# A two-layer block with an LSTM: wider recurrent matmuls, products into unread columns, and an output stage without GpSimd

## What was changed

The state's tiles grow from 8 to 48 columns, 40 of them zeros, so each of the 20 recurrent matmuls adds zeros to the 40 columns behind its own; the cell's place in PSUM moves out of their way. At the end of each of the 128 steps two bf16 matmuls (`keep_clock`) add into columns that nobody reads: 224 columns each in the first 16 steps, 448 in the others. GpSimd's part of the output stage goes to VectorE, with the convolution's taps in fused form, and some slots of the chain move one forward. The last layer norm gets its inverse root by three Newton steps on four columns, spread by TensorE, and no longer by Ln and Exp over 512 columns with two table loads. The fusing matmuls come two steps later. Cut to its core:

```diff
--- before.py
+++ after.py
+WIDE = 6
...
-        hp = sb("hp", [128, 2, 2, B], F16)
+        hp = sb("hp", [128, 2, 2, WIDE * B], F16)
...
-            eng.wait_ge(pads, 7)
+            eng.memset(hp[:, :, :, :], 0.0).then_inc(pads, 1)
+            eng.wait_ge(pads, 8)
...
+        DENSE = 2
...
         def cell(c):
-            return PS[:, LB[c % 2], G4 * CHB:G4 * CHB + B]
+            return PS[:, LB[c % 2], (G4 + 1) * CHB:(G4 + 1) * CHB + B]
...
         def lstm_step(eng, t):
             c, s = divmod(t, CH)
-            def into(g):
-                return gates(c)[:, (s * G4 + g) * B:(s * G4 + g + 1) * B]
+            def into(g, wide=1):
+                at = (s * G4 + g) * B
+                return PS[:, LB[c % 2], at:at + wide * B]
...
-                            mm = eng.matmul(into(g), Wh3[:, i, g * 128:(g + 1) * 128],
+                            mm = eng.matmul(into(g, WIDE), Wh3[:, i, g * 128:(g + 1) * 128],
                                             hp[:, (t - 1) % 2, part, :], start=False, stop=True,
                                             skip_group_check=True)
...
+        def keep_clock(eng, c, t):
+            free = PS[:, LB[(c + 1) % 2], 288:512] if t < PT else PS[:, (c + 1) % 2, CHB:512]
+            for i in range(DENSE):
+                eng.matmul(free, w("identb"), pick32[:, 0:free.shape[1]], start=False, stop=True,
+                           skip_group_check=True)
...
                         last_pe(eng, t)
                         tail_at(tail_pe, eng, t)
+                        keep_clock(eng, c, t)
                 for t in range(T, T + AFTER):
                     tail_at(tail_pe, eng, t)
...
         def last_pe(eng, t):
-            elif 13 <= t < 17:
-                at = slice((t - 13) * 128, (t - 12) * 128)
+            elif t in (13, 14):
                 eng.wait_ge(k_sq, cb + 1)
-                mm = eng.matmul(PS[:, 7, at], meanw, sq[:, at], start=(t == 13), stop=True, skip_group_check=True)
+                for j in (2 * t - 26, 2 * t - 25):
+                    mm = eng.matmul(PS[:, 7, j:j + 1], sq[:, j * 128:(j + 1) * 128], meanw[:, 0:1], start=(j == 0),
+                                    stop=True, skip_group_check=True)
...
+            elif t in (19, 20):
+                eng.wait_ge(k_newton, 11)
+                for j in (2 * t - 38, 2 * t - 37):
+                    mm = eng.matmul(PS[:, 7, j * 128:(j + 1) * 128], rs4[:, j:j + 1].to_broadcast([128, 128]), ident,
+                                    start=(j == 0), stop=True, skip_group_check=True)
...
         def last_act(eng, t):
-            elif t == 17:
-                eng.wait_ge(k_var, cb + 1)
-                eng.preload_act_table_set("natural_log_exp_and_others")
-                eng.activation(sd[:, :], PS[:, 7, :], ACT.Ln, bias=eps[:, 0:1]).then_inc(k_rstd, 1)
-                eng.wait_ge(k_rstd, 2 * cb + 1)
-                eng.activation(sd[:, :], sd[:, :], ACT.Exp, scale=-0.5).then_inc(k_rstd, 1)
-                eng.preload_act_table_set("exp_and_others")
+            elif t == 16:
+                eng.wait_ge(k_newton, 2)
+                eng.activation(rs4[:, :], lf4[:, :], ACT.Exp, scale=-0.5 * LN2 / 2 ** 23, bias=eps[:, 1:2])\
+                   .then_inc(k_guess, 1)
...
         def last_dve(eng, t):
+            elif t == 15:
+                eng.wait_ge(k_var, cb + 1)
+                newton(1, eng.tensor_scalar(var4[:, :], PS[:, 7, 0:4], 1e-5, None, ALU.add))
+                newton(2, eng.tensor_copy(lf4[:, :], var4[:, :].bitcast(U32)))
+            elif t in (16, 17, 18):
+                n = 3 * (t - 16) + 2
+                eng.wait_ge(k_guess, 1)
+                newton(n + 1, eng.tensor_tensor(nt4[:, :], rs4[:, :], var4[:, :], ALU.mult))
+                newton(n + 2, eng.scalar_tensor_tensor(nt4[:, :], nt4[:, :], -0.5, rs4[:, :], ALU.mult, ALU.mult))
+                newton(n + 3, eng.scalar_tensor_tensor(rs4[:, :], nt4[:, :], 1.5, rs4[:, :], ALU.add, ALU.mult))
+            elif t in (20, 21):
+                at = slice((t - 20) * 256, (t - 19) * 256)
...
+                eng.tensor_tensor(ln_f[:, at], cen[:, at], PS[:, 7, at], ALU.mult).then_inc(k_nl, 1)
...
         def tail_dve(eng, p, k):
+            elif k == 3:
+                eng.wait_ge(t_v, p + 1)
+                eng.tensor_tensor(bt(kvs[i][:, :]), tb(kv[i][:, :]),
+                                  dinv[:, ts].unsqueeze(1).to_broadcast([128, B, PT]), ALU.mult).then_inc(t_kvs, 1)
...
+            elif k == 16:
+                eng.wait_ge(t_at, p + 1)
+                eng.tensor_tensor(x3[:, S], x2[:, S], at[i][:, :], ALU.add).then_inc(t_x3, 1)
...
+            elif k == 17:
+                if p == 0:
+                    eng.wait_ge(v_pad, 1)
+                eng.wait_ge(t_vv, p + 1)
+                src, by = tap(0)
+                conv(1, eng.tensor_scalar(cva[i][:, :], src, by, w("fcb"), ALU.mult, ALU.add))
+                src, by = tap(1)
+                conv(2, eng.scalar_tensor_tensor(cva[i][:, :], src, by, cva[i][:, :], ALU.mult, ALU.add))
...
             @block.gpsimd
             def _(eng):
-                for t in range(T + AFTER):
-                    if t == 18:
-                        normalise(eng, PASSES - 1)
-                    tail_at(tail_pool, eng, t)
+                eng.memset(vp[:, 0:PAD], 0.0).then_inc(v_pad, 1)
```

More of the change, by code:

```diff
@@ L878, in moe_act @@
             eng.activation(sgd[:, :], w("decay"), ACT.Sigmoid).then_inc(prep_act, 1)
-            eng.wait_ge(pads, 8)
+            eng.wait_ge(pads, 9)
             for j, (th, kind, i) in enumerate(units):
@@ L1446, in build @@
         stored = sem("stored")
+        var4, lf4, rs4, nt4 = (sb("last_" + n, [128, 4]) for n in ("var", "lf", "rs", "nt"))
+        k_newton, k_guess, k_spread, k_nl = (sem("last_" + n) for n in ("newton", "guess", "spread", "n"))
         AB4, AB5, AB6, AB7 = (PS[:, i, :] for i in (4, 5, 6, 7))
@@ L1467, in last_pe @@
                     mm.then_inc(k_o, 1)
-            elif 13 <= t < 17:
-                at = slice((t - 13) * 128, (t - 12) * 128)
+            elif t in (13, 14):
                 eng.wait_ge(k_sq, cb + 1)
-                mm = eng.matmul(PS[:, 7, at], meanw, sq[:, at], start=(t == 13), stop=True, skip_group_check=True)
-                if t == 16:
+                for j in (2 * t - 26, 2 * t - 25):
+                    mm = eng.matmul(PS[:, 7, j:j + 1], sq[:, j * 128:(j + 1) * 128], meanw[:, 0:1], start=(j == 0),
+                                    stop=True, skip_group_check=True)
+                if t == 14:
                     mm.then_inc(k_var, 1)
-            elif 20 <= t < 28:
-                j, i = divmod(t - 20, 2)
+            elif t in (19, 20):
[3 more added lines that the diff above has]
+                                    start=(j == 0), stop=True, skip_group_check=True)
+                if t == 20:
+                    mm.then_inc(k_spread, 1)
+            elif 22 <= t < 30:
+                j, i = divmod(t - 22, 2)
                 at = slice(j * 128, (j + 1) * 128)
-                eng.wait_ge(k_n, cb + 1)
+                eng.wait_ge(k_nl, 2)
                 mm = eng.matmul(PS[:, 7, at], WfG[:, i, :],
-                                ln_b[:, 2 * j:2 * j + 2, TH:] if i else ln_f[:, at], start=(t == 20), stop=(i == 1),
+                                ln_b[:, 2 * j:2 * j + 2, TH:] if i else ln_f[:, at], start=(t == 22), stop=(i == 1),
                                 skip_group_check=True)
-                if t == 27:
+                if t == 29:
                     mm.then_inc(k_fuse, 1)
@@ L1495, in last_act, with newton @@
                 eng.activation(cen[:, :], PS[:, 1, :], ACT.Copy).then_inc(k_cen, 1)
-            elif t == 17:
-                eng.wait_ge(k_var, cb + 1)
-                eng.preload_act_table_set("natural_log_exp_and_others")
-                eng.activation(sd[:, :], PS[:, 7, :], ACT.Ln, bias=eps[:, 0:1]).then_inc(k_rstd, 1)
-                eng.wait_ge(k_rstd, 2 * cb + 1)
-                eng.activation(sd[:, :], sd[:, :], ACT.Exp, scale=-0.5).then_inc(k_rstd, 1)
-                eng.preload_act_table_set("exp_and_others")
+            elif t == 16:
+                eng.wait_ge(k_newton, 2)
+                eng.activation(rs4[:, :], lf4[:, :], ACT.Exp, scale=-0.5 * LN2 / 2 ** 23, bias=eps[:, 1:2])\
+                   .then_inc(k_guess, 1)
         def last_dve(eng, t):
             cb = PASSES - 1
+            def newton(n, ins):
+                ins.then_inc(k_newton, 1)
+                eng.wait_ge(k_newton, n)
             if t == 0:
                 gated(eng, cb)
-            elif 28 <= t < 32:
-                j = t - 28
+            elif t == 15:
[10 more added lines that the diff above has]
+                at = slice((t - 20) * 256, (t - 19) * 256)
+                eng.wait_ge(k_spread, 1)
+                eng.wait_ge(k_cen, PASSES)
+                eng.wait_ge(k_fuse, 1)
```

(60 more changed lines are left out.)

## What the kernel has to compute

```python
x = x + mamba_both_ways(moe(x, cond))      # two directions, layer norm of each, one fusing product
x = x + ternary_ffn(tanh_rnn(x, cond))     # 128 steps in time
x = x + linear_attn(lstm(x, cond))         # 128 steps in time; cumulative sum, RMS norm
x = x + routed_mlp_and_conv(haar_gate(x))  # top 2 of 8, four are MLPs; causal convolution of 4 taps
# the LSTM:
def step(carry, xw_t):
    prev_h, prev_c = carry
    a = xw_t + prev_h @ Wh
    i, f, o = sigmoid(a[:, :H]), sigmoid(a[:, H:2*H]), sigmoid(a[:, 2*H:3*H])
    g = tanh(a[:, 3*H:])
    next_c = f * prev_c + i * g
    next_h = o * tanh(next_c)
    return (next_h, next_c), next_h
```

## Baseline

| what | value |
|---|---|
| median of 3 runs | 773.11 us |
| the profiled execution's own time | 774.27 us |
| span of the profile | 772.5 us |
| PE busy | 633.2 us (82%) |
| VectorE busy | 587.1 us (76%) |
| ScalarE busy | 451.3 us (58%) |
| GpSimd busy | 434.6 us (56%) |
| mean granted TensorE clock | 0.765 |

### Profiler output for the unedited kernel

The page is one execution under the profiler, slowest core; times in us unless marked ns, Lnnn a source line. Parts: engine busy times, 40 slices in busy tenths (PEclk is TensorE's granted clock), DMA queues, the critical chain, the costliest instruction groups (busy, mean ns, idle before and its releaser), DMA issues. The chain is left out here.

```text
span 772.5 us, 15285 instructions
## 1 busy us (share of the span) xinstructions
PE 633.2 (82%) x5416; PEld 498.9 (65%) x5416; DVE 587.1 (76%) x1542; ACT 451.3 (58%) x1120; POOL 434.6 (56%) x367
## 2 busy tenths in 40 slices
PE   7999588688786878867777788989989999898664
PEld 4333366475565655556656687979878888887653
DVE  4433899899998999987989987435676666767666
ACT  2525789977899988996797861343333333333221
POOL 0650699998999989998998963000303213030323
PEclk9999799889999999999889987555555555555555
DMA  9101233222332223321232320000000000000000
GB/s 358 56 0 48 83 119 111 91 69 73 118 117 83 72 88 101 116 83 68 70 109 73 106 69 0 2 3 2 2 3 5 5 3 6 2 6 1 6 5 8
DMA packets 21851, 45.13 MB, mean 58 GB/s; under 512 B 2448, under 2 KB 3600, under 8 KB 21392
## 3 DMA queue, kind: packets, MB, share of 16 engines
q1 hardware_dynamic: 21776, 44.16, 17.3%
HBM read 43.10 MB, written 1.05 MB: 57 GB/s over the span
## 5 line engine op out<-in xcount | busy, mean ns | idle before, releaser
L1200 PE MATMUL PS<-cf,hC 128*128 128x128 f32 x1024 | 149.8, 294 | 19.1 <-POOL hC L1357 11.5
L1200 PEld LDWEIGHTS PS<-cf,hC 128*128 128x128 f32 x1024 | 126.9, 153 | 48.2 <-POOL hC L1357 18.9
L1357 POOL TENSOR_TENSOR hC<-p,Crow 128x1024 f32<-128x1024 f32 x46 | 108.9, 2369 | 23.7 <-DVE p L1397 23.7
L1137 PE MATMUL PS<-hp,Wh 128*128 128x8 f16 x2540 | 92.5, 170 | 29.8 <-DVE hp L1856 28.6
L1137 PEld LDWEIGHTS PS<-hp,Wh 128*128 128x128 bf16 x2540 | 85.3, 106 | 46.8 <-DVE hp L1856 44.1
L1820 ACT ACTIVATE gt<-PS 128x32 f32<-128x32 f32 x128 | 25.3, 198 | 144.1 <-PE PS L1137 135.2
L1397 DVE TENSOR_TENSOR_SCAN p<-PS,mid 128x1024 f32<-128x1024 f32 x44 | 100.4, 2285 | 11.6 <-ACT PS L1279 7.3
L1327 POOL TENSOR_TENSOR mid<-dtu,Brow 128x1024 f32<-128x1024 f32 x43 | 102.8, 2390 | 5.6 <-DVE dtu L592 5.6
L1279 ACT ACTIVATE PS<-dt,Aneg 128x512 f32<-128x512 f32 x132 | 85.5, 680 | 20.9 <-DVE p L1397 11.3
L1397 DVE TENSOR_TENSOR_SCAN p<-mid,PS 128x1024 f32<-128x1024 f32 x42 | 95.3, 2269 | 0.7 <-ACT mid L1279 0.4
L1294 ACT ACTIVATE p<-dtuT,p 128x256 f32<-128x256 f32 x186 | 80.4, 498 | 0.0
(11 more groups left out here) (331 smaller groups left out, 1320.2 us busy)
## 6 DMA issues: line engine op xcount, KB each, us to landing
Crow<-rows_bc SPq DMA_DIRECT2D x68, 256.0 KB, 3.2
Brow<-rows_bc SPq DMA_DIRECT2D x66, 256.0 KB, 3.2
p<-pack SPq DMA_DIRECT2D x1, 4133.0 KB, 17.0
cb<-conb SPq DMA_DIRECT2D x1, 1184.0 KB, 19.3
p<-pack SPq DMA_DIRECT2D x1, 1024.0 KB, 7.8
p<-pack SPq DMA_DIRECT2D x1, 528.5 KB, 3.8
rows_bc<-dtr SPq DMA_DIRECT2D x4, 128.0 KB, 3.1
y<-res SPq DMA_DIRECT2D x8, 64.0 KB, 1.6
```

Source lines behind the costliest of these rows:

```text
L1137: mm = eng.matmul(into(g), Wh3[:, i, g * 128:(g + 1) * 128], hp[:, (t - 1) % 2, part, :], start=False, stop=True, skip_group_check=True)
L1200: mm = eng.matmul(PS[:, YB[q], at:at + 128], hC[g % RING][:, h, (2 * q + b) * 128:(2 * q + b + 1) * 128], ident, start=(n == 0 and at == 0 ...
L1357: eng.tensor_tensor(hC[g % RING], hst[g % RING], Crow[:, j % CROWS, :].unsqueeze(1).to_broadcast([128, 2, HALF]), ALU.mult)\
```

## A guess before measuring

With the clock doubled, VectorE was taken to set the step at 1.90 us. 127 steps at 0.24 us give 30 us, the last norm about 3, the end 1 or 2: 773 - 35 = 738 us, range 715 to 778.

## Timing with the edit

Change in run time: -1.1%.

The changed kernel takes 763.9 us (median of 4 runs, 763.16 to 764.17) against 772.66 us before in the same comparison: ratio 0.989, interval 0.9874 to 0.9905. It is faster by about 9 us, or 1.1%, where 35 were forecast. The profiled execution took 763.16 us; its span is 761.4 us against 772.5. The two profiles lie 11.1 us apart and not 9, since the profiled execution of before, 774.27 us, was 1.6 us above the median of before.

What follows compares the result with a forecast made beforehand.

Steps and rivals of the forecast that it cites:

- The clock doubled: TensorE in the recurrence: wide zeros and filler return the granted clock from 0.50, 1.2 GHz, to the 2.4 GHz level.
- a step from 2.14 to 1.90 us in the mean: Recurrence: each of 127 steps falls from 2.14 to 1.90 us, 0.24 us each, giving 30 us.
- VectorE's 1.48 us of busy time: Recurrence: VectorE, busy 41.40 us in 60 or 1.48 us a step, then sets the step.
- 0.21 for the moved operations: VectorE in the recurrence: 11 operations a piece moved from GpSimd, 0.30 us each, add 0.21 us a step.
- another 0.21 for waits: VectorE in the recurrence: its waits, given no size of their own, bring the step to 1.90 us.
- TensorE would fit beside this: TensorE at the high clock: RNN and output matmuls save about 0.5 us, paying for filler; everything fits beside the 1.17 us round.
- the 20 matmuls, six times as wide: TensorE, recurrent matmuls of a step: at the doubled clock they shorten little, from 0.74 to perhaps 0.6 us.
- the whole 0.2 us above the lightest step: Recurrence: about 0.2 us a step above 1.91 is other TensorE work that the slow clock lets spill past the round.
- The last norm: Last layer norm: without table loads and 512-wide operations it gives about 3 us, a guess no row prices.
- The end behind the last step: After the recurrence: the pieces behind the last step give 1 or 2 us.
- The way to the slow side: Recurrence: clock stays at 0.50, filler's 0.74 us meets 0.2 us idle TensorE, about 845 us; slower given 0.22.

## Review

### Why the prediction was wrong in size

**The main cause.** The clock doubled as forecast, and the kernel gained 9 us and not 35, because the lightest step did not move, 1.91 us before and after, and because only a third of what stood above it was TensorE's. The 763.9 us lie within the range given, 715 to 778, but so does the time before. On TensorE the lightest step consists of things that the clock hardly touches. The 20 recurrent matmuls of a step took 0.72 us at 8 columns and 1.2 GHz and 0.72 us at 48 columns and 2.4 GHz: they start 27 and 25 ns apart, twelve for the high part of the state, then, after a wait for VectorE to make the low part, eight for the low part, and behind the last one its own 168 or 183 ns. What the shorter gaps give at the high clock, the wait between the two groups (60 ns from start to start against 32) and the longer last matmul nearly take back. Nor do the zeros hide a gain: 20 matmuls of 8 columns took 0.70 us in two steps in which the clock was at 1.00. The timeline of the changed kernel shows the light step at 637 us, and further up a step that VectorE holds (start us, us, engine, line, what):

```profile
631.14 0.35 DVE L1734 SCALAR_TENSOR_TENSOR tail_conv<-vp,p,tail_conv 128x128 f32<-128x128 f32 x1
...
631.52 0.29 DVE L1735 TENSOR_TENSOR tail_conv<-tail_conv,x 128x128 f32<-128x128 f32 x1
...
631.69 0.20 ACT L1834 ACTIVATE gt<-PS 128x32 f32<-128x32 f32 x1 [1.08 <-PE PS L1141]
...
631.85 0.22 DVE L1707 SCALAR_TENSOR_TENSOR tail_nt<-tail_rs,tail_var 128x1 f32<-128x1 f32 x1
...
632.29 0.16 DVE L1710 TENSOR_TENSOR tail_rs<-tail_rs,tail_nu 128x1 f32<-128x1 f32 x1
632.48 0.18 DVE L1857 SCALAR_TENSOR_TENSOR vv<-gt 128x16 f32<-128x16 f32 x1
...
637.30 0.16 DVE L1871 TENSOR_TENSOR Hs<-oo,tc 128x8 f32<-128x8 f32 x1
...
637.44 0.72 PE L1141 MATMUL PS<-hp,Wh 128*128 128x48 f16 x20
637.56 0.17 DVE L1875 TENSOR_TENSOR hp<-Hs,hp 128x8 f16<-128x8 f32 x1
```

At 637 us the low part is written until 637.73, 0.29 us after the first matmul began; the eight behind it cannot start sooner, at any clock. What was measured fits this and not the columns: 24 columns at the full clock took 0.71 us; with 16 matmuls of 64 columns, four high-part ones left out, the lightest step was 1.94 us; with four low-part ones left out instead (as many columns) it was 1.83 us, and the kernel took 755.24 us against 765.24.

The Trainium skill, in "TensorE: Matmul & The Clock Gate" (section "Wait — 56ns, not 53.3ns?"), says that start to start of two matmuls never falls below about 25 ns however narrow they are. The trace agrees: 25 ns at 8, 24 and 48 columns with the clock at 1.00.

**What the steps could give, and gave.** The forecast took a step from 2.14 to 1.90 us in the mean, 30 us in all: VectorE's 1.48 us of busy time, 0.21 for the moved operations and another 0.21 for waits, which no row gave. That TensorE would fit beside this rested on two steps that failed. One said that the 20 matmuls, six times as wide, shorten from 0.74 to perhaps 0.6 us; they stayed at 0.72, so 1.91 us is the lightest step and not the mean. The other put the whole 0.2 us above the lightest step down to other TensorE work that the slow clock lets spill past the round; that part was 0.07 us. The table splits each of the 127 steps of the two profiles by the same records and sums what each part took beyond its share of a light step (1.908 us here, which makes the sums 0.3 larger than with 1.91):

```
us over 127 steps                                    before   after
the 20 matmuls start late                               8.9     2.0
the 20 matmuls take longer                              1.1     2.1
ScalarE takes the gates late (the old norm)             3.0     0.1
VectorE takes the gates late                            9.2    10.8
from there to the high part of the state                4.6    -0.1
sum                                                    26.8    14.9
```

In the first row TensorE was busy with other work for 8.8 of the 8.9 us. So the mean is 2.03 us, the gain 0.09 us a step in place of 0.24, and the 127 steps gave 11.9 us, the norm's share within.

**VectorE's share.** The forecast added 0.21 us a step for the operations moved from GpSimd, put VectorE as what sets the step, and named no return. Half of it is right: of what still stands above the lightest step, VectorE's late start on the gates is most, 10.8 us of 14.9. But 9.2 of it stood there before, and VectorE's busy time rose by only some 0.07 us a step (an estimate: 41.40 and 45.62 us of 60, at 2.13 and 2.02 us a step). In the fence above the gates are ready at about 631.89 us, but `vv` starts at 632.48, behind the convolution and Newton operations of the output stage; that step took 2.48 us. But the move itself gained. With the output stage and the norm changed and nothing else, at the low clock, the kernel took 766.62 us (ratio 0.9926); with the output stage put back on GpSimd and all else kept, 767.73 (ratio 0.9927), where the whole change has 763.9 (0.989). GpSimd's operations had lengthened VectorE's beside them: the last row of the table is 4.6 us before and again 4.6 with the output stage put back, and about nothing in both kernels with it on VectorE (-0.2 at the low clock). The slots of the chain and the form of the convolution changed with the move; what these do alone was not tested. By form from 565 to 700 us, mean ns: with the output stage on GpSimd

```profile
L1887 DVE SCALAR_TENSOR_TENSOR PS<-vv 128x8 f32<-128x8 f32 x65 | 13.1, 202 | 2.2
...
L1696 DVE SCALAR_TENSOR_TENSOR tail_nt<-tail_rs,tail_var 128x1 f32<-128x1 f32 x12 | 3.7, 308 | 0.0
```

and with it on VectorE

```profile
L1861 DVE SCALAR_TENSOR_TENSOR PS<-vv 128x8 f32<-128x8 f32 x67 | 11.7, 175 | 2.3
...
L1707 DVE SCALAR_TENSOR_TENSOR tail_nt<-tail_rs,tail_var 128x1 f32<-128x1 f32 x14 | 3.0, 216 | 0.3 <-DVE tail_conv L1735 0.2
```

The Trainium skill, in "SBUF — State Buffer" (section "Who interferes with whom"), says that a VectorE instruction with two inputs in SBUF contends with a GpSimd instruction that reads SBUF. The Trainium skill adds on the same page (section "Summary: rules for kernel authors") that the second of the two to issue is blocked until the first has finished. The trace agrees in one case: the low part of the state, two SBUF inputs, took 0.35 us beside a GpSimd operation of 0.45 that began 0.12 us earlier, ended 0.02 us behind it, and took 0.17 without one. A Newton operation also ended 0.02 us behind a GpSimd operation, after 0.50 us, but its record begins 0.03 us before the other's, so the trace does not settle that the second to issue is the one that waits. That a port is the means, no run here shows by itself.

**The clock's share.** Over 16 steps of the middle the move to VectorE (with the norm changed too) brought 34.1 to 33.3 us, the clock (with the output stage on GpSimd, where it held) to about 33.2, both together to 32.4: two gains of about the same size that add up. What the clock gives back is only the spill of the other TensorE work past the round, which the forecast had right in kind: the late starts of the 20 matmuls were 10.1 us with the output stage and the norm changed at the low clock and are 2.0 with the clock doubled as well, and the RNN's step fell from 0.43 to 0.21 us in the chain. With the recurrent part of the change alone the kernel was slower, 775.16 us. In its trace the clock fell for some steps, which then took up to 3.0 us; that more such falls make its slower executions is likely, since these were granted less (0.908 in the mean at 780.46 us, 0.931 at 770.38), but no trace of one shows it.

**Smaller terms.** The last norm was to give 3 us: steps 16 to 32 fell by 3.8 us, where other blocks of 16 fell by 1.7, so about 2 are its own; ScalarE's late start alone was 2.9 us of it. The end behind the last step, forecast at 1 or 2, gave 0.2. The way to the slow side, the clock staying at 0.50 with the filler for nothing, was real but did not happen: with 8-column matmuls in place of 48 and the same filler it did, and the kernel took 819.32 us, where 845 was said.

### What to carry to other kernels

Before a faster clock is bought, find the lightest step of the chain and ask which of its pieces shorten with the clock: here a train of narrow matmuls that start some 25 ns apart, the wait for a second operand and the time of the last one did not, and the rest of the step is other engines. What the clock can give is then only what stands above that step, and of this only the part in which TensorE starts late because it is busy: split it by the engine that is late before putting it down to one. And moving work onto the busier engine can pay, where the idler one lengthens the busy one's operations while it runs.

### What the runs showed of the hardware that was not expected

Columns of zeros kept the clock: with 40 zero columns in each recurrent matmul the granted clock was 1.00 from 490 to 728 us, with 16 it came and went (0.64 in the mean from 560 to 620 us), with none it stayed at 0.50 from 479.5 us on, all with the same filler. A TensorE that is busy 60.00 of 60 us was granted 0.50, so the busy time of the records does not tell the clock.

At the low clock the wide train has a price. In steps at 0.50 the 20 matmuls of 48 columns took 0.98 to 1.01 us, starting 40 ns apart, against 0.72 us and 27 ns with 8 columns. The timeline of the changed kernel has it in its first step:

```profile
480.00 0.99 PE L1141 MATMUL PS<-hp,Wh 128*128 128x48 f16 x20
```

The padded kernel loses by every stretch in which the clock falls.

Beside GpSimd, two small VectorE operations lasted until 0.02 us after the GpSimd operation had ended: 0.35 us for one of 8 columns that takes 0.17 alone, and 0.50 for one of a single column that takes 0.22 in the kernel without GpSimd.
